# Column tiles for the dot products, ten looked-up fields, and pairs laid over each other in blocks of four columns

### What does this kernel compute?

```python
e = jnp.stack([tbl_0[ids[:, 0]], ..., tbl_25[ids[:, 25]]], axis=1)      # 512 x 26 x 128
T = jnp.concatenate([dense[:, None, :], e], axis=1)                     # 512 x 27 x 128
Z = jnp.einsum('bnd,bmd->bnm', T, T)
z = Z[:, iu0, iu1]                                                      # 351 pairs
h = jnp.concatenate([z, r_dense], axis=1)                               # 512 x 479
h = jnp.maximum(h @ W_top1 + b_top1, 0.0)                               # 479 x 512
h = jnp.maximum(h @ W_top2 + b_top2, 0.0)                               # 512 x 256
y = h @ W_top3                                                          # 256 x 1
```

### What does the change do?

- The looked-up fields become ten, the gathered ones 16, in 64 transfers. The transposes go four (not three) to a part, two parts to each half of 64 samples. Gathered vectors now come first in `vecs`, then the dense one, then the looked-up ones, and copies of the first four at the end (31 columns).
- The dot products: one product for each sample, its own 32 columns as weights and 27 as moving data, each in one of four column tiles of 32 (`tile_position`), instead of one product for four samples. The results of one half fill one PSUM bank.
- `pairs` has four row tiles instead of six. Each engine copies blocks of four columns, nine pieces for each of its two sample groups and half (18 copies of up to 31 x 64 numbers), where before it was ten copies of 29 x 48 and 2 x 16 for each quarter of a tile. Later pieces partly overwrite earlier ones and wait for them.
- The PSUM of the layers has four banks instead of two, the third layer of a tile is put off to the next tile, and the second layer waits for each part of the first by itself.

```diff
-HOT = [4, 7, 8, 11, 12, 15, 20, 21]
+HOT = [4, 7, 8, 11, 12, 15, 20, 21, 22, 25]
...
-TRIO = 3
-TRIOS = CHUNKS // TRIO
+TURN_AT = {2: (0, 0), 4: (0, 1), 6: (1, 0), 8: (1, 1)}
+PART = 4
+PARTS = CHUNKS // PART
...
-BATCH = 32
-BATCHES = TILE // BATCH
-GROUPS = BATCH // 4
+PER_TILE = TILE // HALF
+GROUPS = HALF // 4
...
-LOW = 3
-SLOTS = (V - LOW) // 4
-COPIES = 2
+COPIES = 4
+ROWS = V + COPIES
+BLOCK = 4
+SLOTS = BLOCK
+PIECES = [(0, 0, ROWS), (1, 1, ROWS), (2, 6, ROWS), (3, 5, ROWS),
+          (0, 2, 24), (1, 4, 20), (2, 1, 8), (3, 2, 12), (0, 3, 16)]
...
-        def spread(engine, copy, m, quads, first, done):
-            tile = m // BATCHES
-            for q in range(4):
+        def spread(engine, copy, h, quads, under, done):
+            tile = h // PER_TILE
+            for i, (q, b, rows_kept) in enumerate(PIECES):
+                first, last = b * BLOCK, min(V, b * BLOCK + BLOCK)
+                if i >= 4:
+                    engine.wait_ge(under, (len(PIECES) - 1) * h + (q + 1 if i < 8 else 5))
                 for j in quads:
-                    col = V * j + LOW + q
-                    cols = dots[QUAD * j:QUAD * j + V + COPIES, m % 2, :, col:col + 4 * (SLOTS - 1) + 1:4]
-                    dst = pairs[QUAD * q:QUAD * q + V + COPIES, tile % 2, :, samples(m, j)]
-                    last = copy(dst, cols.rearrange("p g t -> p t g"))
-                if q == 0:
-                    last.then_inc(first, 1)
-            engine.wait_ge(first, m + 1)
-            for j in quads:
-                cols = dots[QUAD * j:QUAD * j + 2, m % 2, :, V * j + 1:V * j + 3]
-                last = copy(pairs[0:2, tile % 2, 0:2, samples(m, j)], cols.rearrange("p g t -> p t g"))
-            last.then_inc(done, 1)
+                    cols = products_of(h)[QUAD * j:QUAD * j + rows_kept, :, first:last]
+                    dst = pairs[QUAD * q:QUAD * q + rows_kept, tile % 2, 0:last - first, samples(h, j)]
+                    copied = copy(dst, cols.rearrange("p g t -> p t g"))
+                copied.then_inc(under if i < len(PIECES) - 1 else done, 1)
...
                 for g in range(GROUPS):
-                    group = vecs[:, half, part * GROUPS + g, :, :]
-                    last = nc.tensor.matmul(dots[:, m % 2, g, 0:4 * V], group.rearrange("p s v -> p (s v)"),
-                                            group[:, :, 0:V], start=True, stop=True)
+                    for j in range(4):
+                        sample = vecs[:, h, g, j, :]
+                        last = nc.tensor.matmul(products_of(h)[QUAD * j:QUAD * j + QUAD, g, :], sample,
+                                                sample[:, 0:V], start=True, stop=True, tile_position=(0, QUAD * j))
...
             for t in range(TILES):
-                m = BATCHES * t
-                dot_products(m)
+                h = PER_TILE * t
+                dot_products(h)
                 if t:
-                    transposes(2 * t + 1, 0)
+                    if t >= 2:
+                        third_layer(t - 2)
+                    transposes(h + 1, 0)
                     first_layer(t - 1, 0)
-                dot_products(m + 1)
-                if t:
-                    transposes(2 * t + 1, 1)
+                    transposes(h + 1, 1)
                     first_layer(t - 1, 1)
-                    transposes(2 * t + 1, 2)
+                dot_products(h + 1)
+                if t + 1 < TILES:
+                    transposes(h + 2, 0)
+                if t:
                     first_layer(t - 1, 2)
-                dot_products(m + 2)
                 if t + 1 < TILES:
-                    transposes(2 * t + 2, 0)
+                    transposes(h + 2, 1)
                 if t:
                     first_layer(t - 1, 3)
-                if t + 1 < TILES:
-                    transposes(2 * t + 2, 1)
-                dot_products(m + 3)
-                if t + 1 < TILES:
-                    transposes(2 * t + 2, 2)
-                if t:
                     second_layer(t - 1)
-                    third_layer(t - 1)
```

More of the change, by code:

```diff
@@ L23 @@
 CHUNKS = NG // 2
-TRIO = 3
-TRIOS = CHUNKS // TRIO
+TURN_AT = {2: (0, 0), 4: (0, 1), 6: (1, 0), 8: (1, 1)}
+PART = 4
+PARTS = CHUNKS // PART
 TILE = 128
 TILES = B // TILE
-BATCH = 32
-BATCHES = TILE // BATCH
-GROUPS = BATCH // 4
+PER_TILE = TILE // HALF
+GROUPS = HALF // 4
 QUAD = 32
-LOW = 3
-SLOTS = (V - LOW) // 4
-DENSE = NH
-COPIES = 2
+DENSE = NG
+FOUND = NG + 1
+COPIES = 4
[4 more added lines that the diff above has]
+          (0, 2, 24), (1, 4, 20), (2, 1, 8), (3, 2, 12), (0, 3, 16)]
 H1, H2 = 512, 256
@@ L85, in program, with products_of @@
         y_sb = distance[0:1, 0, :]
-        dots = ps("dots", [P, 2, GROUPS, P])
+        dots = ps("dots", [P, 2, BANK])
         turned = ps("turned", [P, 2, BANK])
-        mlp_ps = ps("mlp_ps", [P, 2, BANK])
+        mlp_ps = ps("mlp_ps", [P, 4, BANK])
         def ids_ps(f):
-            return dots[:, f % 2, 0:4, :].rearrange("p g c -> p (g c)")
+            return mlp_ps[:, 2 + f % 2, :]
         def found(f):
             return mlp_ps[:, f % 2, :].rearrange("p (h j g) -> p h j g", h=HALVES, j=4)
-        h1_ps = [mlp_ps[:, i % 2, i // 2 * TILE:i // 2 * TILE + TILE] for i in range(N1)]
-        h2_ps = [mlp_ps[:, o, 2 * TILE:3 * TILE] for o in range(N2)]
-        y_ps = mlp_ps[0:1, 0, 3 * TILE:4 * TILE]
+        def products_of(h):
+            return dots[:, h % 2, 0:GROUPS * V].rearrange("p (g v) -> p g v", v=V)
+        h1_ps = [mlp_ps[:, i, 0:TILE] for i in range(N1)]
+        h2_ps = [mlp_ps[:, o, TILE:2 * TILE] for o in range(N2)]
+        y_ps = mlp_ps[0:1, 2, TILE:2 * TILE]
         ids_in = sem("ids_in")
@@ L117, in program @@
         rows_ready = sem("rows_ready")
-        landed = [sem(f"landed{n}") for n in range(HALVES * TRIOS)]
+        landed = [sem(f"landed{n}") for n in range(HALVES * PARTS)]
         pick_ready = sem("pick_ready")
@@ L132, in program @@
         dots_ready = sem("dots_ready")
-        first_dve = sem("first_dve")
-        first_act = sem("first_act")
+        under_dve = sem("under_dve")
+        under_act = sem("under_act")
         pairs_dve = sem("pairs_dve")
@@ L148, in evacuate @@
         def evacuate(copy, n):
[L149 to L152, removed]
+            half, k = divmod(n, PARTS)
+            src = turned[:, n % 2, 0:PART * P].rearrange("p (f j g) -> p j g f", j=4, g=HALF // 4)
+            at = k * 2 * PART
+            if k == 0:
+                copy(vecs[:, half, :, :, V:ROWS].rearrange("p g j f -> p j g f"), src[:, :, :, 0:COPIES])
@@ L155, in column @@
+            return copy(vecs[:, half, :, :, at:at + 2 * PART].rearrange("p g j f -> p j g f"), src)
         def column(col):
             return vecs[:, :, :, :, col].rearrange("p h g j -> p h j g")
[L160 to L163, removed]
-        def spread(engine, copy, m, quads, first, done):
-            tile = m // BATCHES
-            for q in range(4):
-                for j in quads:
-                    col = V * j + LOW + q
-                    cols = dots[QUAD * j:QUAD * j + V + COPIES, m % 2, :, col:col + 4 * (SLOTS - 1) + 1:4]
-                    dst = pairs[QUAD * q:QUAD * q + V + COPIES, tile % 2, :, samples(m, j)]
-                    last = copy(dst, cols.rearrange("p g t -> p t g"))
-                if q == 0:
-                    last.then_inc(first, 1)
-            engine.wait_ge(first, m + 1)
-            for j in quads:
-                cols = dots[QUAD * j:QUAD * j + 2, m % 2, :, V * j + 1:V * j + 3]
-                last = copy(pairs[0:2, tile % 2, 0:2, samples(m, j)], cols.rearrange("p g t -> p t g"))
-            last.then_inc(done, 1)
@@ new lines, in samples @@
+        def samples(h, j):
+            at = (h * HALF + j * GROUPS) % TILE
+            return slice(at, at + GROUPS)
+        def spread(engine, copy, h, quads, under, done):
[4 more added lines that the diff above has]
+                    engine.wait_ge(under, (len(PIECES) - 1) * h + (q + 1 if i < 8 else 5))
+                for j in quads:
+                    cols = products_of(h)[QUAD * j:QUAD * j + rows_kept, :, first:last]
+                    dst = pairs[QUAD * q:QUAD * q + rows_kept, tile % 2, 0:last - first, samples(h, j)]
+                    copied = copy(dst, cols.rearrange("p g t -> p t g"))
+                copied.then_inc(under if i < len(PIECES) - 1 else done, 1)
@@ L228, in _ @@
                         bass.IndirectOffsetOnAxis(rows[:, h, c:c + 1].bitcast(u32), 0),
-                    ).then_inc(landed[h * TRIOS + c // TRIO], 16)
+                    ).then_inc(landed[h * PARTS + c // PART], 16)
         @block.tensor
@@ L260, in transposes, with dot_products @@
             def transposes(half, k):
-                n = half * TRIOS + k
+                n = half * PARTS + k
                 if n >= 2:
                     pe.wait_ge((vecs_dve, vecs_act)[n % 2], n // 2)
-                pe.wait_ge(landed[n], 16 * TRIO)
-                for c in range(TRIO):
```

(150 more changed lines are left out.)

### Where does the old version spend its time?

One profiled execution on the slowest core, in us unless ns is written; L12 is line 12 of the kernel. 1 busy time (PEld: TensorE's weight loads), 2 busy tenths in 40 slices (PEclk: granted clock), 3 DMA queues, 4 the chain that ended last, 5 costly groups with the idle time before them and its releaser, 6 DMA issues.

```text
span 126.9 us, 2255 instructions
## 1 busy us (share of the span) xinstructions
PE 115.1 (91%) x788; PEld 100.1 (79%) x788; DVE 80.4 (63%) x218; ACT 79.1 (62%) x237; POOL 74.0 (58%) x79
## 2 busy tenths in 40 slices
PE   5979999999999977947999997999997999978983
PEld 5757666766867767937999995999995999967971
DVE  6199999999999607891654655653754763671110
ACT  4189999999999347890744662663762762770111
POOL 6787878877877878787877777787875000000000
PEclk9999999999999999998699999999999999999999
DMA  3998696686999412121212222121212000000000
GB/s 63 245 347 273 249 291 170 186 283 181 232 363 405 150 43 63 43 66 43 62 41 62 54 54 56 48 70 41 62 44 62 5 0 0 0 5 0 0 0 1
DMA packets 5933, 13.85 MB, mean 109 GB/s; under 512 B 2201, under 2 KB 2201, under 8 KB 5794
## 3 DMA queue, kind: packets, MB, share of 16 engines
q1 hardware_dynamic: 3458, 8.96, 22.5%
q0 software_dynamic: 2304, 4.72, 13.0%
q10 hardware_dynamic: 160, 0.02, 0.1%
HBM read 13.70 MB, written 0.00 MB: 108 GB/s over the span
## 4 chain that ended last, share of the span: by engine, by line
PE 51%; DVE 33%; issue 7%; DMA 4%; ACT 3%; ACTq 0%; DVEq 0%
PE dots L283 21%; PE mlp_ps L301 17%; DVE onehot L385 17%; DVE pairs L172 6%; DVE hot_low L392 5%; PE turned L267 4%; DMA hot_rows_sb<-hot_rows 4%; PE mlp_ps L298 3%; DVE vecs L152 3%; PE mlp_ps L255 3%; PE mlp_ps L310 2%; ACT pairs L470 2%; DVE pairs L178 1%; PE mlp_ps L316 1%; PE mlp_ps L318 1%
## 5 line engine op out<-in xcount | busy, mean ns | idle before, releaser
L226 POOL DMA_INDIRECT gathered<-table,rows x72 | 72.0, 1000 | 22.3 <-issue 21.6
L470 ACT ACTIVATE pairs<-dots 29x48 f32<-29x48 f32 (+1 forms) x160 | 31.7, 198 | 28.3 <-PE dots L283 26.3
L172 DVE COPY pairs<-dots 29x48 f32<-29x48 f32 x128 | 25.5, 200 | 25.0 <-PE dots L283 23.2
L283 PE MATMUL dots<-vecs 128*128 128x108 f32 x256 | 31.7, 278 | 3.5 <-DVE vecs L152 2.0
L283 PEld LDWEIGHTS dots<-vecs 128*128 128x128 f32 x256 | 30.1, 194 | 4.5 <-DVE vecs L152 2.2
L385 DVE TENSOR_TENSOR onehot<-dots,hot_rows_sb 128x1536 fp32r<-128x1536 f32 x16 | 27.3, 1751 | 2.6 <-DMA hot_rows_sb<-hot_rows 2.6
L301 PE MATMUL mlp_ps<-pairs,w1p_sb 128*128 128x128 f32 x192 | 24.8, 280 | 0.0
L301 PEld LDWEIGHTS mlp_ps<-pairs,w1p_sb 128*128 128x128 f32 x192 | 23.5, 198 | 0.0
L255 PE MATMUL mlp_ps<-onehot,hot_high 128*128 128x512 f32 x64 | 18.1, 416 | 0.9 <-DVE onehot L385 0.8
L255 PE MATMUL mlp_ps<-onehot,hot_low 128*128 128x512 f32 x64 | 16.1, 393 | 0.0
L255 PEld LDWEIGHTS mlp_ps<-onehot,hot_high 128*128 128x128 f32 x64 | 11.1, 189 | 5.6 <-DVE onehot L385 2.5
(11 more groups left out here) (33 smaller groups left out, 63.6 us busy)
## 6 DMA issues: line engine op xcount, KB each, us to landing
hot_sb<-hot_table SPq DMA_DIRECT2D x8, 512.0 KB, 4.5
wide_ids<-hot_ids SPq DMA_DIRECT2D x8, 256.0 KB, 5.0
w1p_sb<-w_pairs SPq DMA_DIRECT2D x1, 1536.0 KB
gathered<-table,rows POOLq DMA_INDIRECT x72, 2.6
w_sb<-w SPq DMA_DIRECT2D x1, 512.0 KB, 11.0
dense_sb<-dense_t SPq DMA_DIRECT2D x1, 256.0 KB, 9.0
w1d_sb<-w_dense SPq DMA_DIRECT2D x1, 256.0 KB
ids_sb<-ids_and_base SPq DMA_DIRECT2D x1, 40.5 KB, 1.9
```

Source lines behind the costliest of these rows:

```text
L172: last = copy(dst, cols.rearrange("p g t -> p t g"))
L226: nc.gpsimd.indirect_dma_start(gathered[:, h, c, :], None, table, bass.IndirectOffsetOnAxis(rows[:, h, c:c + 1].bitcast(u32), 0),).then_in ...
L283: last = nc.tensor.matmul(dots[:, m % 2, g, 0:4 * V], group.rearrange("p s v -> p (s v)"), group[:, :, 0:V], start=True, stop=True)
L470: return nc.scalar.activation(dst, src, ACT.Copy)
```

### What were the times without the change?

| what | value |
|---|---|
| median of 3 runs | 128.5 us (128.22 to 131.43) |
| the profiled execution's own time | 128.73 us |
| its span in the trace | 126.9 us |
| TensorE matmuls busy | 115.1 us (91%), x788 |
| TensorE weight loads busy | 100.1 us (79%), x788 |
| VectorE busy | 80.4 us (63%), x218 |
| ScalarE busy | 79.1 us (62%), x237 |
| GpSimd busy | 74.0 us (58%), x79 |

### Did it help?

Slower: a run takes 9.2% more time than it did.

| what | before | changed |
|---|---|---|
| median of 10 runs | 128.5 us (128.22 to 131.43) | 143.1 us (139.77 to 144.12) |
| ratio, 95% interval | | 1.092 (1.084 to 1.100) |
| the profiled execution's own time, its span | 128.73, 126.9 us | 142.23, 140.4 us |
| start of the first dot product | 45.96 us | 69.55 us |
| from there to the end | 80.94 us | 70.85 us |

The change is slower; 120.5 us was forecast. The interval goes by the changed kernel's fast runs alone (139.77 and 140.93 us), while the ratio of the two medians is 1.114 and the trace shown is of one of the slower runs.

What follows compares the result with a forecast made beforehand. Lookups paced by VectorE were to bound the kernel up to 45 us, TensorE the end from 46 us. 128.5 + 9.2 - 7.8 - 0.9 - 15 + 6 = 120; predicted 120.5 us, between 113 and 135.

Steps and rivals of the forecast that it cites:

- Two more looked-up fields cost 9.2 us: Lookups, paced by VectorE at about 4.6 us a field: two more fields before the first dot product add 9.2 us.
- The column tiles overlap: Tile stage: 1024 small dot-product records at about 15 ns by partial overlap, 15 us instead of 30 us.
- The forecast's rival: Dot products: no overlap, 37 ns a record, 38 us, time 137 us; slower by over 2% had 0.28.
- The waits of the tile stage: Tile stage: TensorE at some 12.5 us a tile and VectorE at 12 us, neither wholly hidden; 6 us added.
- 23.7 us of work off TensorE: Tile stage, TensorE: 7.8 us less for the first layer, 0.9 us for transposes, 15 us for dot products.
- The weight loads of the first layer: Tile stage, TensorE: first layer from 192 records (23.5 us) to 128, 7.8 us less.
- eight transposes fewer: Tile stage, TensorE: eight fewer transposes at 117 ns spacing give 0.9 us.

### Why was the prediction wrong?

**The main cause of the slowdown was a term that the forecast put at nothing: four waits during the lookups.** The step that failed is the one that added 9.2 us for two more looked-up fields and took the rest of the lookups as unchanged. By it the first dot product should have come at 55 us; it came at 69.6 us. The change makes VectorE and ScalarE copy a part of the transposes out of PSUM in the same field in which TensorE transposes it, where the kernel before did so one field later. TensorE's transposes stand behind that field's whole lookup, so the engine that should prepare the next field idles 3.3 to 4.3 us, four times, and TensorE then lacks its one-hot. With the copies put back one field later and nothing else changed, the kernel took 129.3 us instead of 143.1 (128.4 instead of 139.8 by the fastest runs), and the first dot product came at 55.6 us, 14.0 us sooner. With the copies moved one field sooner in the kernel before, that one took 147.0 us instead of 128.5, all of it ahead of the first dot product. Both directions are shown.

**Two more looked-up fields cost 9.2 us: right.** Without the waits the first dot product comes 9.6 us later than before (55.60 against 45.96 us).

**The column tiles overlap, the dot products fall from 30 us to about 15: right, and a little too careful.** Their weight loads fell from 30.1 to 11.5 us. The forecast said that a record would take 29 ns by its weight columns alone and 15 ns with some overlap. With 16 samples in a row sent through the same tile, a record took 30 ns, and with a new tile for each sample 9.2 ns, both at the full clock; the kernel took 148.7 us with the one order and 129.3 with the other. This is the rule of the Trainium skill, TensorEngine Tiling (Array Packing), Key Properties, that different tiles can load weights and multiply in parallel; the traces agree. The forecast's rival, 137 us from tiles that don't overlap, came near the measured time for another reason: the risk was sought in the wrong place.

**The waits of the tile stage, put at 6 us: mis-sized.** The forecast took 23.7 us of work off TensorE in this stage and gave 6 us back for waits. With the lookups' waits taken away, TensorE's busy time in it fell by 20.5 us (72.39 to 51.88) and its idle time rose by 11.9 us (8.55 to 20.42, from 80.94 - 72.39 and 72.30 - 51.88). The stage so became 8.6 us shorter, not 17.7. That is less than the 9.6 us by which the first dot product came later, and is why the change would have been no gain even without the main cause (ratio 1.016, 1.005 to 1.027). The idle time of TensorE there, in the kernel with the copies put back, stands mostly before the dot products:

```profile
L295 PE MATMUL dots<-vecs 128*32 128x27 f32 x1024 | 13.5, 206 | 14.4 <-DVE vecs L169 9.8 <-issue 3.2 <-ACT vecs L478 1.1
L325 PE MATMUL mlp_ps<-h_sb,w_sb 128*128 128x128 f32 x64 | 9.4, 296 | 4.9 <-DVE h_sb L419 4.9
```

Before the change the dot products had 3.5 us of it and the second layer 0.5 us. The dot products wait for VectorE's copies of the transposes, which stand in its program behind its copies of products. Those stayed as they were, about 4.2 us for a half, while the dot products shrank to 1.3 us, so that each of the two engines waits for the other more than before. The Trainium skill, TensorEngine Tiling (Array Packing), PSUM Bottleneck, says that tiling speeds TensorE up, but not the copies out of PSUM; these rows agree. Copying the transposes out ahead of the products took only 2.7 us off, since the wait moved to the second layer. So the loop through the transposes' copies is one part of it, shown, and the rest is read from the trace alone.

**The clock was left out of the sum.** In the tile stage the granted clock averages 0.98 before, 0.86 in the changed kernel and 0.88 with the copies moved back. It fell to the lower level behind some, not all, of the stretches in which TensorE idled; in the kernel with the copies moved back, for one, it was 0.54 over one half's dot products at 86.94 us, a few microseconds behind a wait of 2.52 us. They took 2.00 us there, and another half's took 1.29 us at the full clock. The weight loads of the first layer, forecast to fall by 7.8 us, fell by 6.2 us in that kernel (23.5 to 17.3). The lower clock is part of why TensorE's work fell by 20.5 us and not by 23.7; how much of it was not measured apart. A smaller slip: of the eight transposes fewer, only six fall into this stage (54 to 48), about 0.7 us instead of 0.9.

### What carries over to other kernels?

When work is regrouped in a pipeline of engines that each run in program order, compare for each handover how many steps the consumer runs behind the producer, before and after. One step less cost 14.0 us of the lookups here, more than the 8.6 us by which the tile stage became shorter. Make that table for the stage that the change barely touches, too. And when one of two alternating engines gets much faster, ask what the other waits for in the loop, since part of the saving comes back as idle time there.

### What did the runs show of the hardware?

- Float32 products of 128 x 32 weights and 27 columns take 9.2 ns a record when each goes to the next of four column tiles, and 30 ns a record in one tile (128 records in 1.18 and 3.83 us, granted clock 1.00), 3.2 times as much. The 30 ns are close to a quarter of the 117 ns that a record with 128 weight columns took before the change. At a lower clock the same records take longer: 5.30 us instead of 3.93 us for a half at a mean granted clock of 0.68.
- The fast stream of small records has holes without a releaser in the profile. In the changed kernel 127 records of the third half end at 83.7 us, and its last one starts at 84.77 us:

```profile
81.57 2.12 PE L295 MATMUL dots<-vecs 128*32 128x27 f32 x127 [4.63 <-DVE vecs L169]
...
84.77 0.26 PE L295 MATMUL dots<-vecs 128*32 128x27 f32 x1 [1.07 <-issue]
```

  The list of transfers has a queue that it calls "instruction" (transfers, MB, share), with twice as many transfers in the changed kernel (second line) as in the kernel before:

```profile
q8 instruction: 6, 0.10, 0.3%
q8 instruction: 12, 0.20, 0.6%
```

  Seven such holes of 0.9 to 2.1 us stand in the traces of the changed kernel, of the one with the copies put back and of the one with the transposes copied first. Each ends 1.4 to 1.5 us after one of these transfers of 16 KB does (83.29 and 84.77 us, for instance). Not every such transfer has a hole behind it, and at 30 ns a record, with the same 12 transfers, there is none of this size. That TensorE waited for its own instructions there fits this, but no run tried it.
